# NF4 dequantisation by numbered chunks, two per attention step and twenty under the FFN, with shared weight buffers and ScalarE rounding h

### What is the reference?

```python
x = x + attention(layernorm(x), wq, wk, wv, wo)      # mask: j <= i and i - j < 64
# FFN: M = 1792
w = NF4_CODE[q].reshape(-1, 64) * absmax[:, None]    # Wg, Wu (M, 512), Wd (512, M)
g = einsum('bsh,mh->bsm', layernorm(x), Wg)
u = einsum('bsh,mh->bsm', layernorm(x), Wu)
x = x + einsum('bsm,hm->bsh', silu(g) * u, Wd)
```

### Which lines change?

Chunks are numbered through all 14 tiles (84 in all). Two per attention step, in all 32 steps, are the first 64; the other twenty run under the first four FFN pairs, five under each. Codes, scales and the DRAM copy are laid out by chunk. The split FFN weights live in the buffers of the split q, k and v weights, and the chunk buffers have space of their own. The rounding of h goes from GpSimd to ScalarE. The FFN loops of GpSimd and VectorE are unrolled for the first four pairs. The rest of `nf_load`, `nf_store` and `nf_lines` changes only in its indices and counts.

```diff
-NF_CHUNKS = 3 * D // CH
-NF_PER_STEP = NF_CHUNKS // 2
-NF_ITS = MT
+
+NF_OF_TILE = 3 * D // CH
+NF_CHUNKS = MT * NF_OF_TILE
+NF_PER_STEP = 2
+NF_PER_IT = 2 * NF_PER_STEP
+NF_ATT = STEPS * NF_PER_STEP
+NF_PAIRS = 4
+NF_PER_PAIR = (NF_CHUNKS - NF_ATT) // NF_PAIRS
...
-        w_ffn = nc.dram_tensor("w_ffn_dram", (MT, P, 3 * D), F32).ap()
+        w_ffn = nc.dram_tensor("w_ffn_dram", (NF_CHUNKS, P, CH), F32).ap()
...
-        with ExitStack() as nf4:
-            nf_q = sb(nf4, "nf_q", [P, 2, CH], I32)
-            nf_am = sb(nf4, "nf_am", [P, 2, CH])
-            nf_line = sb(nf4, "nf_line", [P, 2, 8, CH])
-        wf_hi = sb(ctx, "wf_hi", [P, 2, 3, D], F32R)
-        wf_lo = sb(ctx, "wf_lo", [P, 2, 3, D], F32R)
+        nf_q = sb(ctx, "nf_q", [P, 2, CH], I32)
+        nf_am = sb(ctx, "nf_am", [P, 2, CH])
+        nf_line = sb(ctx, "nf_line", [P, 2, 8, CH])
+
+        qkv_hi = sb(ctx, "qkv_hi", [P, QKV_COLS], F32R)
+        qkv_lo = sb(ctx, "qkv_lo", [P, QKV_COLS], F32R)
+        wf_hi, wf_lo = (w[:].rearrange("p (t m d) -> p t m d", t=2, m=3) for w in (qkv_hi, qkv_lo))
 
 
         with ExitStack() as att:
             xnT_hi = sb(att, "xnT_hi", [P, KC, SEQ], F32R)
             xnT_lo = sb(att, "xnT_lo", [P, KC, SEQ], F32R)
-            qkv_hi = sb(att, "qkv_hi", [P, QKV_COLS], F32R)
-            qkv_lo = sb(att, "qkv_lo", [P, QKV_COLS], F32R)
...
+            def nf_at(i, it, m):
+
+                n = it * NF_PER_IT + m
+                return slice(n, n + 1) if i is None else bass.ds(i * NF_PER_IT + n, 1)
...
-            def iteration(i, it, next_g, nf, nf_next, stored=True):
+            def iteration(i, it, next_g, stored=True):
 
 
                 if stored:
-                    nf_store(i, it - 1, NF_CHUNKS - 1)
-                    if nf:
-                        nf_load(i, it, 1)
+                    nf_store(i, it - 1, 3)
+                    nf_load(i, it, 1)
                 if next_g is not None:
                     load_qkv(i, it + 1, next_g)
-                if nf:
-                    nf_store(i, it, 0)
-                    nf_load(i, it, 2)
-                    nf_store(i, it, 1)
-                    nf_load(i, it, 3)
-
-                    nf_store(i, it, 2)
-                    nf_load(i, it, 4)
+                nf_store(i, it, 0)
+                nf_load(i, it, 2)
+
+                nf_store(i, it, 1)
+                nf_load(i, it, 3)
                 if next_g is not None:
                     load_wo(i, it + 1, next_g)
-                if nf:
-                    nf_store(i, it, 3)
-                    nf_load(i, it, 5)
-                    nf_store(i, it, 4)
-                    if nf_next:
-                        nf_load(i, it + 1, 0)
+                nf_store(i, it, 2)
+                nf_load(i, it + 1, 0)
...
-            iteration(None, 0, 1, True, True, stored=False)
+            iteration(None, 0, 1, stored=False)
             with sp.Fori(0, N_KV - 2) as i:
-                iteration(i, 1, group(i, 2), True, True)
-            iteration(None, N_KV - 1, 0, True, True)
-            with sp.Fori(0, NF_ITS - N_KV - 1) as i:
-                iteration(i, N_KV, group(i, 1), True, True)
-            iteration(None, NF_ITS - 1, NF_ITS - N_KV, True, False)
-            iteration(None, NF_ITS, NF_ITS - N_KV + 1, False, False)
-            iteration(None, NF_ITS + 1, None, False, False, stored=False)
-
-            for k in range(2):
-                sp.wait_ge(sem(f"nf_stored{k}"), 16 * MT * NF_CHUNKS // 2)
+                iteration(i, 1, group(i, 2))
+            iteration(None, N_KV - 1, 0)
+            with sp.Fori(0, N_KV - 1) as i:
+                iteration(i, N_KV, group(i, 1))
+            iteration(None, ITS - 1, None)
+
             sp.wait_ge(sem("wo_split"), 4 * ITS)
             for i in range(PAIRS):
                 if i:
 
                     sp.wait_ge(sem("gateup_split"), i * 4)
                     sp.wait_ge(sem("down_split"), i * 2)
-                sp.dma_start(wf_raw, w_ffn[2 * i:2 * i + 2].rearrange(
-                    "t p (m d) -> p t m d", m=3)).then_inc(sem("wf_loaded"), 16)
+
+                last = min(NF_OF_TILE * (2 * i + 2), NF_CHUNKS)
+                for k in range(2):
+                    sp.wait_ge(sem(f"nf_stored{k}"), 16 * ((last + 1 - k) // 2))
+                sp.dma_start(wf_raw.rearrange("p t m d -> p (t m d)").rearrange("p (n c) -> p n c", c=CH),
+                             w_ffn[2 * NF_OF_TILE * i:2 * NF_OF_TILE * (i + 1)].rearrange("n p c -> p n c")
+                             ).then_inc(sem("wf_loaded"), 16)
+
+                if i < NF_PAIRS:
+                    for n in range(NF_ATT + NF_PER_PAIR * i, NF_ATT + NF_PER_PAIR * (i + 1)):
+                        nf_store(None, 0, n - 1)
+                        if n + 1 < NF_CHUNKS:
+                            nf_load(None, 0, n + 1)
+                    if i == NF_PAIRS - 1:
+                        nf_store(None, 0, NF_CHUNKS - 1)
...
-                for m in range(NF_PER_STEP) if nf else ():
+                for m in range(NF_PER_STEP):
...
-                for m in range(NF_PER_STEP, NF_CHUNKS) if nf else ():
+                for m in range(NF_PER_STEP, NF_PER_IT):
                     nf_lines(i, it, m)
 
             split_qkv(None, 0, 0, PIECES)
-            iteration(None, 0, True)
-            with pool.Fori(0, NF_ITS - 1) as i:
-                iteration(i, 1, True)
-            iteration(None, NF_ITS, False)
-            iteration(None, NF_ITS + 1, False, last=True)
+            iteration(None, 0)
+            with pool.Fori(0, ITS - 2) as i:
+                iteration(i, 1)
+            iteration(None, ITS - 1, last=True)
...
-            def round_h(i, off):
-                for n in range(8):
-                    tb, t = n // 2, n % 2
-                    pool.wait_ge(sem("h_ready"), (8 * off + n + 1) if i is None else i * 8 + (8 * off + n + 1))
-                    waits_end()
-                    pool.tensor_scalar(hT_hi[:, t, STEP * tb:STEP * tb + STEP], h_full[:, t, :],
-                                       1.0, None, ALU.mult).then_inc(sem("h_rounded"), 1)
-
+            def pair_ahead(i, p):
+
+                pool.wait_ge(sem("wf_loaded"), of_pair(i, p, 16, 32))
+                pool.wait_ge(sem("up_ready"), of_pair(i, p, 8, 8))
+                split_wf(i, p + 1, (0, 1), "gateup")
+
+                pool.wait_ge(sem("down_ready"), of_pair(i, p, TILES, TILES))
+                wf_down(i, p + 1)
+
+
+            pool.wait_ge(sem("proj_ready"), 6 * STEPS)
             pool.wait_ge(sem("wf_loaded"), 16)
             split_wf(None, 0, (0, 1), "gateup")
             wf_down(None, 0)
-            with pool.Fori(0, PAIRS - 1) as i:
-                round_h(i, 0)
-
-                pool.wait_ge(sem("wf_loaded"), i * 16 + 32)
-                pool.wait_ge(sem("up_ready"), i * 8 + 8)
-                split_wf(i, 1, (0, 1), "gateup")
-
-                pool.wait_ge(sem("down_ready"), i * TILES + TILES)
-                wf_down(i, 1)
-            round_h(None, PAIRS - 1)
+            for p in range(NF_PAIRS):
+                for n in range(NF_PER_PAIR):
+                    nf_lines(None, 0, NF_ATT + NF_PER_PAIR * p + n)
+                pair_ahead(None, p)
+            with pool.Fori(0, PAIRS - 1 - NF_PAIRS) as i:
+                pair_ahead(i, NF_PAIRS)
...
+            def round_h(i, p, n):
+                cols = slice(STEP * (n // 2), STEP * (n // 2) + STEP)
+                act.wait_ge(sem("h_ready"), of_pair(i, p, 8, n + 1))
+                copy(hT_hi[:, n % 2, cols], h_full[:, n % 2, :]).then_inc(sem("h_rounded"), 1)
+
             for tb in range(4):
                 t = 4 * tb + SEQ_TILES
                 silu(None, 0, 2 * tb)
                 if tb < 2:
                     norm2_hi(t)
                     norm2_hi(t + 1)
+                if tb:
+                    round_h(None, 0, 2 * tb - 1)
                 silu(None, 0, 2 * tb + 1)
                 if tb < 2:
                     norm2_hi(t + 2)
                     norm2_hi(t + 3)
+                round_h(None, 0, 2 * tb)
                 if tb == 0:
                     stds(12, 16, 2 * TILES)
+            round_h(None, 0, 7)
             with act.Fori(0, PAIRS - 1) as i:
                 for n in range(8):
                     silu(i, 1, n)
+                    if n:
+                        round_h(i, 1, n - 1)
+                round_h(i, 1, 7)
...
-            def step(i, c, nf=(True, True, True), ahead=True, extra={}):
+            def step(i, c, nf=(True, True), ahead=True, extra={}):
...
                     if nf[place]:
                         it, m = c // 2, u * NF_PER_STEP + place - 1
                         if m < 0:
-                            it, m = it - 1, NF_CHUNKS - 1
+                            it, m = it - 1, NF_PER_IT - 1
                         for part in parts:
                             part(i, it, m)
...
                     values_lo(i, c + 1)
```

(108 more changed lines are left out.)

### What did one profiled run look like?

How to read it: one execution, slowest core, us unless ns; L and a number is a source line. 1 busy time by engine, 2 the same in 40 slices (tenths; PEclk the granted TensorE clock), 3 DMA queues, 4 the chain that set the end, 5 groups by cost and what they waited for, 6 DMA issues and landing times.

```text
span 1661.7 us, 26981 instructions
## 1 busy us (share of the span) xinstructions
PE 1645.2 (99%) x8504; PEld 1402.3 (84%) x8504; DVE 1066.5 (64%) x1959; ACT 635.5 (38%) x1788; POOL 891.2 (54%) x1288
## 2 busy tenths in 40 slices
PE   9999999999999999999999999999999999999999
PEld 8888888888888888888888888888788888888887
DVE  5687787787778888877877877734843423323324
ACT  3555445555444554555445554444410010000000
POOL 3757666676666667566666766422433334434431
PEclk9999999999999999999999999999999999999999
DMA  5222323222332222222232222211101011011002
GB/s 190 69 67 84 102 84 97 66 77 66 94 103 87 81 67 78 67 79 88 97 101 68 77 66 86 92 43 56 38 1 38 0 38 38 0 38 38 0 0 101
DMA packets 58000, 110.74 MB, mean 67 GB/s; under 512 B 7392, under 2 KB 41696, under 8 KB 53856
## 3 DMA queue, kind: packets, MB, share of 16 engines
q1 hardware_dynamic: 48736, 94.40, 16.8%
q10 hardware_dynamic: 9216, 15.73, 4.0%
HBM read 79.17 MB, written 15.20 MB: 57 GB/s over the span
## 4 chain that ended last, share of the span: by engine, by line
PE 96%; DVE 2%; issue 1%; POOL 1%; ACT 0%; POOLq 0%; DVEq 0%
PE ps_r L989 52%; PE ps_o L989 13%; PE ps_p L989 9%; PE ps_s L989 9%; PE ps_s L1110 7%; PE ps_p L1124 3%; PE ps_p L1062 1%; PE ps_s L1000 1%; PE ps_p L1185 1%; POOL hT_hi L427 1%; DVE stats L676 1%; DVE resid L946 0%; DVE h_full L932 0%; PE ps_r L1000 0%; DVE masked_s L768 0%
## 5 line engine op out<-in xcount | busy, mean ns | idle before, releaser
L989 PE MATMUL ps_r<-xnT_hi,qkv_hi 128*128 128x512 f32 x768 | 312.9, 407 | 0.3 <-DVE xnT_lo L696 0.3
L989 PE MATMUL ps_r<-xnT_hi,qkv_lo 128*128 128x512 f32 x768 | 300.4, 391 | 0.0
L989 PE MATMUL ps_r<-xnT_lo,qkv_hi 128*128 128x512 f32 x768 | 300.1, 391 | 0.0
L371 POOL TENSOR_TENSOR probs<-probs,rsum 128x512 f32<-128x512 f32 x128 | 136.5, 1067 | 222.7 <-DVE rsum L784 222.7
L548 ACT ACTIVATE probs<-masked_s,negmax 128x128 f32<-128x128 f32 x512 | 199.1, 394 | 100.5 <-DVE negmax L776 100.4
L427 POOL TENSOR_SCALAR hT_hi<-h_full 128x512 fp32r<-128x512 f32 x56 | 95.2, 1699 | 211.6 <-DVE h_full L932 211.6
L989 PE MATMUL ps_r<-wo_hi,oT_hi 128*128 128x512 f32 x512 | 205.9, 402 | 0.0
L989 PE MATMUL ps_r<-wo_lo,oT_hi 128*128 128x512 f32 x512 | 200.4, 391 | 0.0
L989 PE MATMUL ps_r<-wo_hi,oT_lo 128*128 128x512 f32 x512 | 200.0, 391 | 0.0
L356 POOL TENSOR_SCALAR nf_line<-nf_line 128x256 f32<-128x256 f32 x420 | 179.9, 428 | 26.3
L652 ACT ACTIVATE silu_g<-ps_s 128x512 f32<-128x512 f32 x56 | 33.5, 599 | 398.8 <-PE ps_s L989 398.8
(11 more groups left out here) (97 smaller groups left out, 3678.2 us busy)
## 6 DMA issues: line engine op xcount, KB each, us to landing
w_raw<-w_qkv_dram SPq DMA_DIRECT2D x15, 1536.0 KB, 6.7
w_raw<-w_o_dram SPq DMA_DIRECT2D x16, 1024.0 KB, 4.9
vshift<-vtile ACTq DMA_DIRECT2D x48, 256.0 KB, 3.4
nf_q<-codes_dram SPq DMA_DIRECT2D x84, 128.0 KB, 2.2
nf_am<-absmax_dram SPq DMA_DIRECT2D x168, 64.0 KB, 2.5
w_ffn_dram<-nf_line SPq DMA_DIRECT2D x84, 128.0 KB, 1.8
w_raw<-w_ffn_dram SPq DMA_DIRECT2D x7, 1536.0 KB, 6.3
out_dram<-resid SPq DMA_DIRECT2D x16, 256.0 KB, 2.0
```

What stands on the lines that cost most here:

```text
L371: pool.tensor_tensor(p, p, rsum[:, j, :, None].broadcast_to([P, 4, P]), ALU.mult).then_inc(sem("normalised"), 1)
L989: last = pe.matmul(ps, s, m, start=(a == 0), stop=(a == n - 1))
```

### What were the times without the change?

| | before |
|---|---|
| median of 3 runs | 1663.95 us (1663.71 to 1664.88) |
| profiled execution | 1663.47 us, span 1661.7 us |
| TensorE matmul busy | 1645.2 us (99%) |
| VectorE busy | 1066.5 us (64%) |
| ScalarE busy | 635.5 us (38%) |
| GpSimd busy | 891.2 us (54%) |
| mean granted TensorE clock | 0.997 |
| load of one pair's weights, w_ffn_dram to w_raw | x7, 1536 KB, median 6.3 us from issue to landing |
| matmuls ps_r, ps_o, ps_p, ps_s at L989 in the chain that ended last | 52%, 13%, 9%, 9% |

### What was predicted before the run?

TensorE was taken to bound the kernel, busy 1645.2 of 1661.7 us. The sum was 1664 + 15 + 12 + 3 - 2 - 0.5, about 1692 us, between 1676 and 1707 (slower 0.92, same 0.03, faster 0.05).

### What happened to the run time?

Slower: a run takes 1.9% more time than it did.

The changed kernel takes 1694.79 us (median of five runs, 1693.59 to 1695.61) against 1663.71 us of the kernel before in the same session: a ratio of 1.0187, with a 95% interval of 1.0173 to 1.0201. It is 31.1 us slower. Its profiled execution took 1695.61 us, with a span of 1693.8 us, 32.1 us more than the span before.

The account below looks back on a forecast made before the run.

Parts of the forecast that it names:

- Attention gives back at most 1 us: Attention steps: two chunks per step instead of three give back at most 1 us, entered in the sum as -0.5.
- The start of the FFN comes 15 us later: Last attention step: first weight load waits behind a late chunk store (1193), split ends 1208.5; FFN starts 15 us later.
- Chunks between the adds cost 12 us: First pair's down products: four chunks between residual adds freeing two banks, 4.3 less 1.4 us each, about 12 us.
- the late second load 3 us: End of first pair: second pair's weights load behind the third chunk, split ends after last down product, 3 us more.
- Chunks under gate and up products cost nothing: Pairs two to four: chunks under gate and up products, 5.4 us per pair of products, a bank to spare; counted nothing.
- ScalarE's rounding of h takes away 2.1 us of waits for residual adds: Down products: quicker rounding of h on ScalarE removes 2.1 us of waits for residual adds, entered as -2.

### Why the total came out right while two of its terms did not

The main cause of the slowdown is where chunks were put: in the last attention step ahead of the first FFN load, and between the residual adds of the first pair's down products. In those two places they hold up TensorE. The fifteen chunks under the gate and up products of pairs two to four do not. With no chunk from the last attention step to the end of the first pair, and 23 under the later pairs, the kernel took 1655.3 us instead of 1694.8 (its first load of FFN weights then comes early too).

The forecast was 1692 us, and 1694.8 was measured. The gain in attention was put too small, and the time that TensorE loses at half clock was not counted; these two errors have opposite signs. Spans of the two profiled executions, stage by stage:

| stretch | forecast | measured | from the traces |
|---|---|---|---|
| attention, up to step 30 | -0.5 us | -6.7 us | copy of v at 1133.39 before, 1126.70 after |
| from there to the first gate product | +15 us | +13.2 us | 1193.67 before, 1200.18 after, less the lead |
| the first pair | +12 and +3 us | +26.4 us | 69.5 us before, 95.9 us after |
| from the second pair on | -2 us | -0.9 us | 398.6 us before, 397.7 us after |
| sum | +27.5 us | +32.0 us | |

**Attention gives back at most 1 us: wrong.** The forecast compared two steps with three chunks to two with hardly any, near the end of the second sequence, found them 0.1 us apart, and took that for all 32. It did not look at steps 1 and 17, where VectorE also computes eight variances at the end (6.3 us from 102.5 to 108.8). There the third chunk stood ahead of them, the masking of the next step came late, and TensorE waited 2.3 and 2.2 us and lost about 3 and 4 us, part of it behind the second wait at a lower clock (0.66 from 692 to 697). When VectorE worked on only 8 of the 256 columns of these two chunks, and left out the rest, the kernel before took 6.3 us less.

**The start of the FFN comes 15 us later: right in mechanism, 1.8 us too much.** The forecast had the first pair's weights load behind the store of a chunk that VectorE finishes late, and put that store at 1193. It was issued at 1182.5, since attention ran 6.7 us ahead and VectorE did its work in that step sooner than reckoned. From there to the first gate product it took 17.7 us, not 15.5: two microseconds passed before the load was issued, and it took 7.4 us instead of 6.3 (the median of the seven loads rose from 6.3 to 7.0 us; whether the layout by chunk does that was not tested). TensorE waited 8.4 us for the split, and some 5 us more in the last step for VectorE's adds and differences (3.3 and 1.7 us). With the load moved ahead of the stores of the two chunks before it (61 and 62) the FFN began 8.2 us sooner, 0.7 us of them won earlier, and the kernel took 1684.7 us. With no chunk in the last step at all it began another 5.4 us sooner.

**Chunks between the adds cost 12 us, and the late second load 3 us: right in mechanism, mis-sized.** The forecast was that four chunks between the adds, which free two banks, starve TensorE, and that the second pair's split ends after the last down product. The waits are 10.9 us for the adds (12 forecast) and 5.6 us for the second split (3 forecast), 16.5 us against 15. The step that failed is that the sum stopped at the waits. Behind all of these waits but the last for an add (1.8 us), and behind the 8.4 us at the start of the FFN, TensorE ran for all or most of the next twelve products at half clock, 1.2 GHz instead of 2.4: twelve products took 4.59 us instead of 2.72 three times in the down phase (5.6 us), 5.49 us at the start of the FFN (2.8 us) and 5.35 us at the start of the second pair (2.6 us). That is 11.0 us that no term of the forecast held. The two levels are those that the Trainium skill names (TensorE: Matmul & The Clock Gate, Part 1): the gate passes either half or all of the pulses. The rows agree: 446 ns per product at the start of the second pair and a granted clock of 0.53, against 227 ns and 1.00 elsewhere; in the down phase about eight of each twelve are slow, and the clock is 0.63 over 4.6 us. Moving the chunks from the down phase to later pairs, and the second pair's load ahead with them, brought the down phase to 21.8 us and the kernel to 1671.9 us. With that load alone moved ahead, the wait for the second split was gone and the kernel took 1689.8 us.

**Chunks under gate and up products cost nothing: right.** With no chunk from the last attention step to the end of the first pair, the second pair took 65.30 us with five chunks under it, all of it busy. One pair of gate and up products takes 5.44 us. In that pair a chunk took VectorE 3.1 us, or 4.1 us beside GpSimd's lines, and its own two operations some 1.3 us, so both fit. In the changed kernel the time from the second pair on, without the 2.6 us of half clock at its start, was 395.1 us with fifteen chunks in it; it was 395.0 us in the kernel before with ScalarE rounding h and no chunk there.

**ScalarE's rounding of h takes away 2.1 us of waits for residual adds: right.** The kernel before with this alone took 2.4 us less, and the waits were gone. That the size fits is in part luck: the later pairs won about 3.5 us (in the changed kernel 0.9 us, with 2.6 us of half clock against it), and the first pair lost 1.2 us.

The error in attention (6.2 us too little gained) and the missing half clock (11.0 us) were most of what was wrong, and largely cancelled. That the total came within 3 us is in part luck.

### What carries over to other kernels?

A chunk of background work is free only where its engine has slack before the next wait of the engine that bounds: between adds that free two PSUM banks, 4.0 us of it cost some 4.6 us a time, half clock included, and beside gate and up products nothing. Before moving such work, look for the steps that are unlike the others (a sequence switch, the last step, the first pair), and ask what stands behind the work in each in-order queue; a weight load issued behind a chunk's store inherits its lateness. And when a forecast has TensorE wait for some microseconds, add what it can lose afterwards at half clock: here 1.9 to 2.8 us behind each of five waits of 2.7 to 8.4 us.

### What did the runs show of the hardware that was not expected?

Whether the clock fell did not follow from the length of the last wait alone. In the changed kernel the first twelve products took 5.49 us behind a wait of 8.4 us, and 4.87 us behind one of 7.0 us in the kernel with no chunk in its first down phase. In the down phase of the changed kernel it fell to 0.83 of full on average (1256 to 1286) with waits of only 2.7 to 3.6 us, which came every 10 us; behind a fourth wait, of 1.8 us, the next six products ran at full speed. Behind the same wait of 3.6 us twelve products took 4.59 us there, and 5.47 us in the kernel that loads the first pair's weights early, where a next wait of 2.2 us was followed by full speed. What decides between these cases was not tested.

VectorE's operations on 256 columns of chunk lines took 0.42 us each where GpSimd was idle (as it was until 1242.05) and up to 0.62 us beside GpSimd's own lines (from 1253.87), 3.1 us and 4.0 to 4.3 us for a chunk. Rows of VectorE's timeline in the changed kernel, for the same operation in both cases:

```profile
1234.63 0.42 DVE L740 SCALAR_TENSOR_TENSOR nf_line<-nf_line 128x256 f32<-128x256 f32 x1
...
1254.48 0.62 DVE L740 SCALAR_TENSOR_TENSOR nf_line<-nf_line 128x256 f32<-128x256 f32 x1
```

The Trainium skill (SBUF — State Buffer, section "Who interferes with whom") says that VectorE operations with two SBUF inputs and GpSimd operations that read SBUF take turns on one shared pair of ports. These rows agree with it, though no run here took the lines away from GpSimd.
